# The shifted copy of a tile in a windowed attention stack: a second TensorE transpose replaced by two on-chip transfers in every step

### Which function is being tuned?

```python
def _L0_ffn_ref(x, Wqkv, q_scale, k_scale, Wo, ln_g, ln_b, W1, b1, W2, b2):
    # WINDOW = 32, HEADS = 16, DIM_HEAD = 64, DEPTH = 6
    def local_attention(q, k, v):
        # windows of 32 tokens; each sees its own 32 keys and the 32 before
        bk2, bv2 = (look(bk), look(bv))
        mask = (it < jb) | (it > jb + w) | (jb == -1)
        sim = jnp.einsum('bhwie,bhwje->bhwij', bq, bk2) * QK_SCALE
        sim = jnp.where(mask, -jnp.finfo(sim.dtype).max, sim)
        attn = jax.nn.softmax(sim, -1)
        out = jnp.einsum('bhwij,bhwje->bhwie', attn, bv2)
    for i in range(DEPTH):
        x = attn_layer(shift_tokens(x), Wqkv[i], q_scale[i], k_scale[i], Wo[i]) + x
        x = ffn_layer(shift_tokens(x), ln_g[i], ln_b[i], W1[i], b1[i], W2[i], b2[i]) + x
    return x

x = x + 0.5 * _L0_ffn_ref(_layernorm(x), ...)
x = x + _L0_attn_ref(_layernorm(x), ...)
x = x + 0.5 * _L0_ffn_ref(_layernorm(x), ...)
```

### What does the change do?

PE transposes only the tile itself (`S[:, 512:640]`), and ACT copies only that to `x_win[u % 3][:, 1, :]`. The copy moved by 32 rows is made of it by two transfers on SP's queue: rows 0 to 95 of this tile go to rows 32 to 127 of `[:, 0, :]`, and rows 96 to 127 of the tile before it go to rows 0 to 31. Three semaphores `shifted`, one for each of the three buffers, count them. PE waits for them before `means`; ACT waits before it overwrites a buffer that the transfers of unit u - 2 still read. Since the wait for each step now stands on SP's queue, the loads and stores of weights are put into the steps, behind that step's two transfers. The cleared columns of `arena` grow by `x_win`, which is moved ahead of `zeroed`, because unit 0 reads a buffer that nothing has filled (its mask hides these values).

```diff
+def shifts(block, u):
+
+    return block * (UNITS // 3) + u // 3 + 1 if u >= 0 else 0
...
+        x_win = [carve(2 * D).rearrange("p (k d) -> p k d", k=2) for _ in range(3)]
         zeroed = used[0]
-        x_win = [carve(2 * D).rearrange("p (k d) -> p k d", k=2) for _ in range(3)]
...
+        shifted = [sem(f"shifted{n}") for n in range(3)]
...
-            for layer in range(DEPTH):
-                if layer >= 1:
-                    sp.wait_ge(vo_ps, 2 * layer)
-                    load_fold(layer)
-                    if layer >= 2:
-                        sp.wait_ge(y2_ps, (layer - 1) * TILES // 2)
-                        sp.wait_ge(fold_out[layer % 2], 32 * (layer // 2))
-                    load_w1(layer)
-                    load_qk(layer)
+            def shift_rows(st):
+                u = st.unit(0)
+                here, above = x_win[u % 3], x_win[(u - 1) % 3]
+                sp.wait_ge(xw_sb, st.tiles(u))
+                wait(sp, mean_ps, st.tiles(u - 3))
+                sp.dma_start(here[WIN:P, 0, :], here[0:P - WIN, 1, :]).then_inc(shifted[u % 3], 16)
+                sp.dma_start(here[0:WIN, 0, :], above[P - WIN:P, 1, :]).then_inc(shifted[u % 3], 16)
+
+            def store_folded(layer):
                 sp.wait_ge(vo_sb, 2 * layer + 2)
                 sp.wait_ge(w1g_done, layer + 1)
                 sp.dma_start(vo_scr[layer], w_vo[:, layer % 2].rearrange("p h n -> p (h n)"))\
                   .then_inc(fold_out[layer % 2], 16)
                 sp.dma_start(w1_scr[layer], w_1[:, layer % 2, :]).then_inc(fold_out[layer % 2], 16)
+
+            def first_stack(st):
+                if not st.on(0):
+                    return
+                u = st.unit(0)
+                shift_rows(st)
+                if u == 5:
+                    store_folded(0)
+                    sp.wait_ge(vo_ps, 2)
+                    load_fold(1)
+                    load_w1(1)
+                    load_qk(1)
+                layer, t = u // TILES + 1, u % TILES
+                if layer < DEPTH and layer >= 2 and t == 8:
+                    sp.wait_ge(y2_ps, (layer - 1) * TILES // 2)
+                    sp.wait_ge(fold_out[layer % 2], 32 * (layer // 2))
+                    load_w1(layer)
+                    load_qk(layer)
+                if layer < DEPTH and t == 14:
+                    store_folded(layer)
+                    if layer + 1 < DEPTH:
+                        sp.wait_ge(vo_ps, 2 * layer + 2)
+                        load_fold(layer + 1)
+
+            def second_stack(st):
+                if not st.on(0):
+                    return
+                u = st.unit(0)
+                shift_rows(st)
+                layer, t = u // TILES + 1, u % TILES
+                if 2 <= layer < DEPTH and t == 8:
+                    sp.wait_ge(y2_ps, DUOS + (layer - 1) * TILES // 2)
+                    load_qk(layer)
+                    load_folded(layer)
+
+            steps(0, first_stack)
...
-            for layer in range(2, DEPTH):
-                sp.wait_ge(y2_ps, DUOS + (layer - 1) * TILES // 2)
-                load_qk(layer)
-                load_folded(layer)
+            steps(1, second_stack)
...
-                    act.activation(x_win[u % 3].rearrange("p k d -> p (k d)"), S[:, 512:512 + 2 * D], ACT.Copy)\
-                       .then_inc(xw_sb, 1)
+                    wait(act, shifted[(u + 1) % 3], 32 * shifts(st.block, u - 2))
+                    if u == 0:
+                        act.wait_ge(zero_done, st.block + 1)
+                    act.activation(x_win[u % 3][:, 1, :], S[:, 512:512 + D], ACT.Copy).then_inc(xw_sb, 1)
...
-                    for k in range(2):
-                        last = pe.transpose(S[:, 512 + k * D:512 + (k + 1) * D],
-                                            stream[:, c0 - WIN + k * WIN:c0 - WIN + k * WIN + P], ident[:])
-                    last.then_inc(xw_ps, 1)
+                    pe.transpose(S[:, 512:512 + D], stream[:, c0:c0 + P], ident[:]).then_inc(xw_ps, 1)
...
                     pe.wait_ge(xw_sb, st.tiles(v))
+                    pe.wait_ge(shifted[v % 3], 32 * shifts(st.block, v))
```

### Where does the old version spend its time?

One profiled execution on the slowest core, in us unless ns is written; L12 is line 12 of the kernel. 1 busy time (PEld: TensorE's weight loads), 2 busy tenths in 40 slices (PEclk: granted clock), 3 DMA queues, 4 the chain that ended last, 5 costly groups with the idle time before them and its releaser, 6 DMA issues. The chain is left out here.

```text
span 3399.3 us, 103004 instructions
## 1 busy us (share of the span) xinstructions
PE 3225.4 (95%) x42016; PEld 2198.2 (65%) x42016; DVE 2963.0 (87%) x5370; ACT 2529.9 (74%) x4368; POOL 2537.7 (75%) x1365
## 2 busy tenths in 40 slices
PE   6999999999999999997897899999999999999997
PEld 3666666666666666664554566666666666666665
DVE  7999999899999899994577899899999999999995
ACT  5777877777878777772576687777777777777773
POOL 7888888888888788880002988888888888888881
PEclk9999999999999999997798999999999999999998
DMA  2110010010010000001000000000000000000000
GB/s 81 50 31 2 21 31 2 21 31 2 21 31 2 20 19 2 2 30 52 1 2 1 2 2 2 33 2 2 33 2 2 33 2 2 34 2 2 2 2 14
DMA packets 31050, 53.30 MB, mean 16 GB/s; under 512 B 11510, under 2 KB 24054, under 8 KB 27254
## 3 DMA queue, kind: packets, MB, share of 16 engines
q1 hardware_dynamic: 30582, 46.71, 4.2%
HBM read 37.26 MB, written 9.44 MB: 14 GB/s over the span
## 5 line engine op out<-in xcount | busy, mean ns | idle before, releaser
L442 POOL TENSOR_TENSOR arena<-arena 128x1024 f32<-128x1024 f32 x384 | 722.8, 1903 | 395.2 <-DVE arena L547 395.2
L435 POOL TENSOR_TENSOR arena<-arena 128x1024 f32<-128x1024 f32 x384 | 906.8, 2361 | 30.6 <-DVE arena L557 0.6
L426 POOL TENSOR_TENSOR arena<-arena 128x1024 f32<-128x1024 f32 x384 | 767.2, 1998 | 47.0 <-ACT arena L793 33.9
L1038 PE MATMUL ps_a<-w_qk,stream 128*128 128x512 f32 x1536 | 755.8, 615 | 13.1 <-DVE arena L557 11.7
L1053 PE MATMUL ps_h<-arena,w_vo 128*128 128x256 f32 x3072 | 729.0, 380 | 12.0 <-DVE arena L547 6.1
L793 ACT ACTIVATE arena<-ps_a 128x512 f32<-128x512 f32 x768 | 419.0, 602 | 312.5 <-PE ps_a L1038 303.2
L1053 PEld LDWEIGHTS ps_h<-arena,w_vo 128*128 128x128 f32 x3072 | 562.0, 191 | 85.7 <-issue 8.0
L557 DVE TENSOR_TENSOR arena<-ps_a,arena 128x1024 f32<-128x1024 f32 x384 | 467.1, 1216 | 48.8 <-ACT arena L793 48.4
L563 DVE TENSOR_REDUCE arena<-arena 128x16 f32<-128x1024 f32 x384 | 462.9, 1205 | 35.9 <-ACT arena L799 35.9
L1031 PE MATMUL ps_t<-ident,arena 128*128 128x128 f32 x3072 | 401.9, 274 | 29.5 <-ACT arena L804 20.6
L799 ACT ACTIVATE arena<-arena 128x1024 f32<-128x1024 f32 x384 | 413.4, 1077 | 8.7 <-ACT arena L793 0.4
(11 more groups left out here) (154 smaller groups left out, 4993.5 us busy)
## 6 DMA issues: line engine op xcount, KB each, us to landing
w_qk<-fWqkv SPq DMA_DIRECT2D x12, 1024.0 KB, 5.3
vo_scr<-w_vo SPq DMA_DIRECT2D x6, 1024.0 KB, 5.5
w_vo<-vo_scr SPq DMA_DIRECT2D x6, 1024.0 KB, 7.3
arena<-fWqkv SPq DMA_DIRECT2D x6, 512.0 KB, 7.8
arena<-fWo SPq DMA_DIRECT2D x6, 512.0 KB, 8.4
w<-fW SPq DMA_DIRECT2D x12, 192.0 KB, 5.9
w<-fW SPq DMA_DIRECT2D x6, 341.0 KB, 3.3
w_scr<-w SPq DMA_DIRECT2D x6, 341.0 KB, 7.5
```

The lines of the kernel that those rows point to most:

```text
L426: pool.tensor_tensor(swapped.rearrange("p (c d) -> p c d", d=DH), raw[n].rearrange("p (c d) -> p c d", d=DH), tab.unsqueeze(1).to_broadcas ...
L435: pool.tensor_tensor(r, r, swapped, ALU.add).then_inc(add_s, 1)
L442: pool.tensor_tensor(r, r, rn[u % 2][:, n * HEADS:(n + 1) * HEADS].unsqueeze(2) .to_broadcast([P, HEADS, DH]), ALU.mult).then_inc(rot_s, 1)
L1038: last = pe.matmul(A[:, n * 512:(n + 1) * 512], stream[:, c0:c0 + P], w_qk[:, u // TILES % 2, off:off + 512], start=True, stop=True)
```

### How long did it take before?

| | |
|---|---|
| median of 3 executions | 3415.97 us |
| lowest, highest | 3413.2, 3417.86 us |
| profiled execution, its own time | 3401.12 us |
| its span, first to last instruction | 3399.3 us |
| TensorE busy in it | 3225.4 us, 95% |
| VectorE, POOL, ScalarE busy | 2963.0 (87%), 2537.7 (75%), 2529.9 (74%) us |
| TensorE's mean granted clock | 0.980 of full speed |

### What was predicted before the run?

PE was taken to bound even steps and DVE odd ones. Saving 10.6 us of transposes less 1.4 us of fetch stalls gave -9.2 us, from a median of 3415.97 to 3406.8 us, range 3395 to 3416.

### Did it help?

The kernel now needs 0.61% less time.

The changed kernel takes 3392.79 us (median of 4 executions, 3392.61 to 3395.61), the kernel before 3414.59 us beside it (3410.22 to 3417.86): a ratio of 0.9939, 95% interval 0.9926 to 0.9952. The forecast was 3406.8 us, its range 3395 to 3416.

A forecast was written before the change was run, and what follows sets the result against it.

The forecast's parts named there:

- (a): One of two PE transposes goes in each step: 0.11 us saved in 96 even steps, 10.6 us; odd steps gain nothing.
- PE alone is the bound: Rival: PE bounds odd steps too, so all 21.1 us of the removed transposes come, giving 3396 us; chance 0.14.
- 14.85 us from the profiled execution to the median: Gap between the kernel before's profiled execution, 3401.12 us, and its median, 3415.97 us, carried over unchanged to the forecast.
- (b): ACT copies 128 columns instead of 256 after the transpose: nothing gained.
- (c): 384 new transfers on SP's queue: landing of 2.3 to 8.7 us hidden by 30.2 us of cover.
- (f): New semaphore waits on PE, ACT and SP: taken as 0, with ends 0 and 8.6 us.
- (g): Larger memset at L460, 2.23 us to about 2.90, twice: 0 to 1.3 us, taken as 0.
- (d): New transfer packets delay PE's instruction fetches near the scores: 1.4 us slower, with ends -7 to +7 us.
- (e): SP's weight loads and stores move into the steps behind each step's transfers: cost nothing, only changing which scores meet them.
- -7 (two stalls like that at 1129.60 gone): Favourable end of the instruction-fetch term: two PE stalls in the scores, like one of 3.55 us, disappear.
- near 21: Sign to check afterwards: PE's total stalls in the scores (L1207) stay near 21 us, from 20.8 us before.

The follow-up runs named there:

- e11: Kernel before with only the tile's own transpose, no transfers, and weight loads held until the next projection: 3393.16 us, ratio 0.9946 to the kernel before.
- e9: Changed kernel with its weight loads of step 8 held until the next step's projection: 3395.73 us, ratio 0.9944 to the kernel before.
- e5: Kernel before, both transposes, with weight loads of layers 2 to 5 held until the next query projection, behind the scores: 3405.6 us, ratio 0.9969.
- e2: Kernel before with only SP's new order of weight loads and stores, no transfers, both transposes: 3410.76 us, ratio 0.9989.
- e8: Kernel before with 32 one-column products (128 instructions) added at PE's start: 3413.07 us, ratio 1.0001.
- e6: Kernel before with 64 one-column products (256 instructions) added at PE's start: 3425.39 us, ratio 1.0035.

### Why was the prediction wrong?

**(a) held in its size.** 0.11 us in each even step, none in the odd ones, a pair from 30.63 to 30.52 us. One of its signs did not come: in odd steps PE does not wait 0.11 us longer for L619 but for DVE's L610, one product earlier. The other rival's number, 3396 for "PE alone is the bound", lies nearer to the result than the forecast, but its mechanism is not there: odd steps are 14.84 us in every profile. The forecast's 14.85 us from the profiled execution to the median was scatter of one execution: the changed kernel's profiled execution lies 2.8 us above its median, not below.

**(b), (c), (f), (g) held** at nothing. ACT waits for the transpose as often as before, 88 times. The landing takes 1.9 us beside 30 us of cover, PE waits for no transfer, and e11 beside e9 prices transfers and waits together at 2.6 us, inside the scatter. The memset takes 2.87 us instead of 2.23.

**(d) and (e) failed, together.** In (d) I asked what the new 64 KB of a step do to the instruction fetches, sized it at 0.2 us at most for each fetch, and took +1.4 us. That was the wrong traffic: the new packets are harmless. What counts is the old traffic, megabytes of weights, and (e), "Cost nothing; it moves which scores meet a megabyte in flight", moved just that. The term was not zero but about -10 us: e5, which moves only those loads, measures -10.6 by its executions and -9.3 in the 176 steps; in the changed kernel the two long stalls were worth 10.4 us, with some 2 us lost again to shorter ones. The new place of the loads is not (e) alone: with SP's order but without the transfers (e2) they went 1.5 us ahead of the scores and other long stalls came. Its price was in reach. I had the end "-7 (two stalls like that at 1129.60 gone)", but took a stall at its length of 3.5 us, without the 3.4 us at half the granted clock behind it, which the windows around 1129.60 show. That end, 3415.97 - 10.6 - 7 = 3398.4, lay within the range, whose lower end came from another case; at its real price it would have been 3394.9, with 3392.8 measured. That there were two such stalls to lose is luck: they come and go with the count of instructions, and e8, with 128 more, has one.

One of the forecast's own signs pointed there: the stalls of the scores went from 20.8 to 14.6 us, where "near 21" was forecast.

**The check that would have shown it**: 3.55 us in one row is a sixth of all 25 stalls. I priced the 25 by their mean, 0.83 us. Asking where the longest ones stand (both in scores beside a load issued 2.4 us earlier, none beside the loads issued 0.6 us earlier) leads straight to a term of the change, since (e) moves those issues.

**What stays open.** That a long stall is a fetch held up by a load is shown: e5 moves the load, the packet of the same fetch goes 3.0 us earlier by the scores, and the stall is 3.0 us shorter; e8 moves the fetch, and the stall moves. That loads issued late don't make one inside the scores is shown by count. Why 0.6 us ahead is safe and 2.4 us is not is only argued: the fetch that the scores need may then be under way before the load's packets fill the engines. The packet of the fetch at 1129.60 went at 1127.27, within the load's packets, 1123.2 to 1129.2; at the load of 872.9 to 878.6 us, which has no stall, one went before, at 871.15, and the next at 877.56, when the scores were done. But a fetch within a load need not stall: in the changed kernel one went at 1159.44, 1.1 us after its scores began and within a load, and PE did not stop. Open too is whether the gain is nearer to 18 us, as in the steps, or to 21.8, as in the medians (16 to 25 us by the interval).

### What carries over to other kernels?

When a change moves a queue's large transfers, treat their new place as a term of its own: ask beside which dense stretch of small instructions they now run. A few long stalls of TensorE count with the slow clock behind them, here 5.0 to 5.5 us for a stall of 3.1 to 3.6 in the kernel before. In this kernel a launch that must go was better placed at the start of the dense stretch, or behind it, than a couple of microseconds ahead. And where executions scatter by nearly 30 us, add up the repeating steps of a profile: here that sum repeats within about 1 us and parts the causes that the medians could not.

### What did the runs show of the hardware?

The profile counts the instruction packets on the same 16 DMA engines as the weights: 337 packets of 16 KB in this kernel. A fetch that meets a load of 1.6 to 2.6 MB held TensorE for 2.4 to 3.6 us inside the scores in nine steps of 40. Shifting the program by 256 instructions left the stalls at their loads (e6), by 128 moved them (e8). The Trainium skill, "Runtime: NRT & Kernel Launch", section "Instruction fetch mechanics", says that the program streams in blocks of 256 instructions, which these two runs bear out, and that crossing into a new block is mostly hidden. That agrees with the trace too: beside 337 fetches there are 17 to 27 stalls of the scores in each execution, 14.6 to 22.7 us in all, if all of these are fetches.

Each of the two long stalls of the kernel before is followed by 3.4 us at the 1.2 GHz level, though TensorE was full before it and after. In the 176 steps of that profile these are the only stretches at that level; the steps of e5, which has no long stall, have none.
